# P.V of a two-layer graph network with V stationary in four column groups, row scales spread by matmuls

**Trace summary.** One profiled execution on the slowest core, in us unless ns is written; L12 is line 12 of the kernel. 1 busy time (PEld: TensorE's weight loads), 2 busy tenths in 40 slices (PEclk: granted clock), 3 DMA queues, 4 the chain that ended last, 5 costly groups with the idle time before them and its releaser, 6 DMA issues.

```text
span 2037.7 us, 49236 instructions
## 1 busy us (share of the span) xinstructions
PE 1773.6 (87%) x14594; PEld 1504.3 (74%) x14594; DVE 1674.8 (82%) x4945; ACT 820.6 (40%) x1937; POOL 1305.3 (64%) x1711
## 2 busy tenths in 40 slices
PE   5999999488888888888888888888888888888887
PEld 4888888477777777777777777777777777777775
DVE  5555555588899989888888888889998989998976
ACT  4555554133343333333333333334343334333332
POOL 3433433367777777777777777777777777777764
PEclk9999999788899998988888888899999899999877
DMA  4444443256565555555555555555555555555544
GB/s 171 144 139 144 139 139 104 73 112 120 120 123 120 121 118 119 118 118 117 118 119 119 117 119 117 118 118 124 119 120 118 119 118 124 119 119 119 119 84 94
DMA packets 599266, 244.48 MB, mean 120 GB/s; under 512 B 545906, under 2 KB 562290, under 8 KB 599154
## 3 DMA queue, kind: packets, MB, share of 16 engines
q1 hardware_dynamic: 599154, 243.38, 52.3%
HBM read 75.52 MB, written 33.55 MB: 54 GB/s over the span
## 4 chain that ended last, share of the span: by engine, by line
DVE 30%; PE 28%; issue 16%; POOL 3%; DVEq 2%; ACT 1%; DMA 0%; POOLq 0%; SPq 0%; ACTq 0%
PE ps_g L1216 10%; PE ps_g L1140 8%; DVE a L1006 6%; DVE nonzero L1014 6%; PE ps_s L1172 5%; DVE row_scale L1027 4%; DVE o_raw L1023 4%; PE ps_o L1187 3%; DVE least L1006 2%; DVE k L989 2%; PE ps_g L1125 2%; DVE q L987 2%; DVE v_rest L994 1%; POOL ln_scale L817 1%; DVE ot L1037 1%
## 5 line engine op out<-in xcount | busy, mean ns | idle before, releaser
L837 POOL TENSOR_TENSOR prob<-prob 128x512 f16<-128x512 f32 x512 | 600.9, 1174 | 44.4 <-issue 1.8
L903 ACT ACTIVATE prob<-a,least 128x256 f32<-128x256 f32 x1024 | 453.7, 502 | 389.5 <-DVE least L1006 388.4
L835 POOL TENSOR_SCALAR prob<-prob 128x512 f16<-128x512 f32 x512 | 316.2, 618 | 401.4 <-ACT prob L903 354.0
L1140 PE MATMUL ps_g<-h2t,attn_hi 128*128 128x256 f32 x2048 | 392.8, 319 | 63.1 <-DVE v_rest L994 46.0
L1140 PEld LDWEIGHTS ps_g<-h2t,attn_hi 128*128 128x128 f32 x2048 | 317.6, 215 | 85.3 <-DVE v_rest L994 50.8
L1006 DVE CUSTOM_DVE_ANT_0 a<-ps_s,bias 128x256 f32<-128x256 f32 x1024 | 370.5, 416 | 8.7 <-issue 3.8
L1014 DVE TENSOR_REDUCE nonzero<-a 128x2 f32<-128x512 f32 x512 | 343.1, 676 | 0.0
L1187 PE MATMUL ps_o<-v,pt 128*128 128x98 bf16 x4096 | 292.8, 220 | 8.9 <-DMA pt<-prob 8.1
L1172 PE MATMUL ps_s<-k,q 32*128 32x256 f32 x3072 | 273.5, 313 | 6.3 <-DVE k L989 2.5
L1187 PEld LDWEIGHTS ps_o<-v,pt 128*128 128x128 f16 x4096 | 224.7, 105 | 72.3 <-issue 52.9
L1172 PEld LDWEIGHTS ps_s<-k,q 32*128 32x128 f32 x3072 | 217.9, 202 | 47.2 <-issue 24.5
(11 more groups left out here) (110 smaller groups left out, 2566.8 us busy)
## 6 DMA issues: line engine op xcount, KB each, us to landing
x_in<-in_x SPq DMA_DIRECT2D x32, 512.0 KB, 4.4
out_t_scratch<-out_t SPq DMA_DIRECT2D x32, 512.0 KB, 3.0
h<-in_x SPq DMA_DIRECT2D x32, 512.0 KB, 5.5
out_t<-out_t_scratch SPq DMA_DIRECT2D x32, 512.0 KB, 4.4
out<-result SPq DMA_DIRECT2D x64, 256.0 KB, 2.3
adj_t_in<-in_adj_t SPq DMA_DIRECT2D x32, 256.0 KB, 3.3
adj_in<-in_adj SPq DMA_DIRECT2D x32, 256.0 KB, 5.6
pt<-prob SPq DMA_TRANSPOSE x512, 3.1
```

What stands on the lines that cost most here:

```text
L835: pool.tensor_scalar(prob16[:, h % 4, 0], prob[:, h % 2], 1.0, 1.0, ALU.mult, ALU.mult).then_inc(p_hi_ready, 1)
L837: pool.tensor_tensor(prob16[:, h % 4, 1], prob[:, h % 2], prob16[:, h % 4, 0], ALU.subtract).then_inc(p_lo_ready, 1)
L903: op = act.activation(prob[:, h % 2, t], a[:, h % 2, t], ACT.Exp, bias=least[:, h % 4, t:t + 1], scale=-1.0)
L1140: op = pe.matmul(ps_g[:, QK_BANK[t], w * N:(w + 1) * N], (attn_hi, attn_lo)[s][:, w * KT + k, t * P:(t + 1) * P], h2t[:, m, k], start=((s, ...
```

**Old kernel.**

| what | value |
|---|---|
| median of 3 runs (lowest, highest) | 2038.4 us (2038.18, 2039.16) |
| the profiled execution: its own time, its span | 2039.51 us, 2037.7 us |
| PE, PEld busy | 1773.6 us (87%), 1504.3 us (74%) |
| DVE busy | 1674.8 us (82%) |
| ACT, POOL busy | 820.6 us (40%), 1305.3 us (64%) |
| chain that ended last, by engine | DVE 30%, PE 28%, issue 16% |
| one graph in stage two (the same projection of two graphs starts at 1121.48 and at 1172.94 us) | 51.46 us |

**Reference program.**

```python
h = relu(layernorm(x)); x = x + gnn(h, adj)          # layer 1: routed expert, batch norm
h = relu(layernorm(x)); x = x + attention(h)         # layer 2
# attention, B=32, N=256, D=512, 16 heads, hd=32
q, k, v = split(h @ Wq.T), split(h @ Wk.T), split(h @ Wv.T)
a = einsum('bhnd,bhmd->bhnm', q, k) * D**-0.5 + 2 * adj
row_nonzero = any(a != 0, axis=-1)
p = softmax(where(row_nonzero, a, -inf)); p = where(isnan(p), 0, p)
o = einsum('bhnm,bhmd->bhnd', p, v)
return merge(o) @ Wo.T
```

**Patch.** P is now the moving operand and V the stationary one: for four heads at a time, each head's V part (32 columns) sits in its own column group, 12 matmuls of 256 columns per head add the two parts of P and the three of V in place in PSUM, and O comes out transposed, so that its transposes go. The row sum comes from the exponential (`accum_out`), in place of the column of ones. The row scales (one number per node and head) are brought into the transposed form by 16 matmuls with the identity per half graph (`spread_scales`), copied by ACT and multiplied in by DVE. The high part of P of the odd heads is made by ACT, that of the even heads by POOL; the subtraction for the low part of O moves from DVE to POOL. The transposed P has 8 slots in place of 4, `a` has 4 in place of 2; to make room, the inputs of the next graph and `result` have one buffer in place of two. The diff, cut to its core:

```diff
-VW = 3 * HD + 2
+VW = 3 * HD
+HH = H // 2
+QUAD = HPT
+PT_SLOTS = 2 * QUAD
+AS = 4
...
-AT_O = (13 + EARLY, 17 + EARLY)
+AT_PV = tuple(QUAD * c + QUAD - 1 for c in range(KT))
+AT_INVERSE = (5, 13)
+AT_SPREAD = (6, 14)
+AT_OT = (8, 16)
...
-GATHER_LATER = (5, 7, 9)
...
-    a = sb("a", [P, 2, NT, N])
-    least = sb("least", [P, 4, NT])
+    a = sb("a", [P, AS, NT, N])
+    row_inv = sb("row_inv", [P, 2, NT, HH])
+    row_scale = sb("row_scale", [P, 2, NT, HH])
     prob16 = sb("prob16", [P, 4, 2, NT, N], F16)
-    o_raw = sb("o_raw", [P, NT, 2, HD])
+    pt = sb("pt", [P, PT_SLOTS, 2, NT, NT, P], F16)
...
-    ps_o = ps("ps_o", [P, 2, 512])
+    ps_o = ps("ps_o", [P, 2, 2 * N])
+    ps_r = ps("ps_r", [P, 2, 2 * N])
...
         def transpose_prob(i, u, h):

             g = H * (2 * i + u) + h
-            if not isinstance(g, int) or g > 3:
-                wait_alone(sp, pv_in_psum, g - 3)
+            if h % QUAD == 0 and (not isinstance(g, int) or g >= PT_SLOTS):
+                wait_alone(sp, pv_in_psum, KT * (2 * i + u) + h // QUAD - 1)
             wait_alone(sp, p_lo_ready, g + 1)
-            sp.dma_start_transpose(pt[:, h % 4].rearrange("p c t m n -> p (c t m) n"),
-                                   prob16[:, h % 4].rearrange("p c t n -> p (c t n)")).then_inc(pt_landed[h % 4], 16)
+            slot_of = h % PT_SLOTS
+            sp.dma_start_transpose(pt[:, slot_of].rearrange("p c t m n -> p (c t m) n"),
+                                   prob16[:, h % 4].rearrange("p c t n -> p (c t n)")).then_inc(pt_landed[slot_of], 16)

...
         def split_prob(i, u, h):
-            g = H * (2 * i + u) + h
-            wait_past(pool, pt_landed[h % 4], 16 * (H // 4 * (2 * i + u) + h // 4))
-            wait_alone(pool, exp_ready, g + 1)
-            pool.tensor_scalar(prob16[:, h % 4, 0], prob[:, h % 2], 1.0, 1.0, ALU.mult, ALU.mult).then_inc(p_hi_ready, 1)
-            pool.wait_ge(p_hi_ready, g + 1)
+
+            b = 2 * i + u
+            g = H * b + h
+            if h % 2 == 0:
+                wait_past(pool, pt_landed[(h - 4) % PT_SLOTS], 16 * (2 * b + h // PT_SLOTS + (h % PT_SLOTS >= 4)))
+                wait_alone(pool, exp_ready, g + 1)
+                pool.tensor_scalar(prob16[:, h % 4, 0], prob[:, h % 2], 1.0, 1.0, ALU.mult, ALU.mult).then_inc(p_hi_pool, 1)
+                pool.wait_ge(p_hi_pool, HH * b + h // 2 + 1)
+            else:
+                wait_past(pool, pt_landed[(h - 4) % PT_SLOTS], 16 * (2 * b + h // PT_SLOTS + (h % PT_SLOTS >= 4)))
+                wait_alone(pool, p_hi_act, HH * b + h // 2 + 1)
             pool.tensor_tensor(prob16[:, h % 4, 1], prob[:, h % 2], prob16[:, h % 4, 0], ALU.subtract).then_inc(p_lo_ready, 1)
+
+        def ot_low(i, u, half):
+            n = 2 * (2 * i + u) + half
+            wait_alone(pool, ot_hi_ready, n + 1)
+            pool.tensor_tensor(ot[:, 1, 2 * half:2 * half + 2].rearrange("p k n -> p (k n)"), ot_raw[:, half],
+                               ot[:, 0, 2 * half:2 * half + 2].rearrange("p k n -> p (k n)").bitcast(F32),
+                               ALU.subtract).then_inc(ot_lo_ready, 1)

...
+            for half in range(2):
+                if s == AT_OT[half] + 1:
+                    ot_low(i, u, half)
...
+        def copy_scale(i, u, half):
+            n = 2 * (2 * i + u) + half
+            wait_past(act, ot_lo_ready, n - 1)
+            act.wait_ge(scale_in_psum, n + 1)
+            act.activation(ot_raw[:, half], ps_r[:, half], ACT.Copy).then_inc(scale_copied, 1)
+
         def ot_high(i, u, half):
             b = 2 * i + u
             wait_past(act, projected, NT * b)
-            act.wait_ge(ot_in_psum, 2 * b + half + 1)
-            act.activation(ot[:, 0, 2 * half:2 * half + 2], ps_g[:, half], ACT.Copy).then_inc(ot_hi_ready, 1)
+            act.wait_ge(ot_raw_ready, 2 * b + half + 1)
+            act.activation(ot[:, 0, 2 * half:2 * half + 2].rearrange("p k n -> p (k n)"), ot_raw[:, half],
+                           ACT.Copy).then_inc(ot_hi_ready, 1)

         def softmax_exp(i, u, h):
             g = H * (2 * i + u) + h
             wait_past(act, p_lo_ready, g - 1)
             act.wait_ge(biased_ready, g + 1)
             for t in range(NT):
-                op = act.activation(prob[:, h % 2, t], a[:, h % 2, t], ACT.Exp, bias=least[:, h % 4, t:t + 1], scale=-1.0)
+                op = act.activation(prob[:, h % 2, t], a[:, h % AS, t], ACT.Exp, bias=least[:, h % AS, t:t + 1], scale=-1.0,
+                                    accum_out=row_sum[:, u, h // HH, t, h % HH:h % HH + 1])
             op.then_inc(exp_ready, 1)
+
+        def prob_high(i, u, h):
+            b = 2 * i + u
+            wait_past(act, pt_landed[(h - 4) % PT_SLOTS], 16 * (2 * b + h // PT_SLOTS + (h % PT_SLOTS >= 4)))
+            act.wait_ge(exp_ready, H * b + h + 1)
+            act.activation(prob16[:, h % 4, 0], prob[:, h % 2], ACT.Copy).then_inc(p_hi_act, 1)

...
                 softmax_exp(*head)
+                if head[2] % 2 == 1:
+                    prob_high(*head)
             pieces(i, u, s + MID, last)
+            for half in range(2):
+                if s == AT_SPREAD[half] + 1:
+                    copy_scale(i, u, half)
+                if s == AT_OT[half]:
+                    ot_high(i, u, half)
...
         def add_bias(i, u, h):

             g = H * (2 * i + u) + h
-            wait_past(dve, exp_ready, g - 1)
-            wait_past(dve, nonzero_ready, g - 1)
+            wait_past(dve, exp_ready, g - AS + 1)
+            wait_past(dve, nonzero_ready, g - AS + 1)
             if h == 0:
                 dve.wait_ge(bias_ready, 2 * i + u + 1)
             wait_alone(dve, scores_in_psum, H // 2 * (2 * i + u) + h // 2 + 1)
             for t in range(NT):
-                op = dve.tensor_tensor_reduce(a[:, h % 2, t], ps_s[:, h % 2, t], bias[:, u, t], -1.0, BIG,
-                                              ALU.add, ALU.min, least[:, h % 4, t:t + 1])
+                op = dve.tensor_tensor_reduce(a[:, h % AS, t], ps_s[:, h % 2, t], bias[:, u, t], -1.0, BIG,
+                                              ALU.add, ALU.min, least[:, h % AS, t:t + 1])
             op.then_inc(biased_ready, 1)

...
-        def gather_two(i, u, c):
-
-            n = H // 2 * (2 * i + u) + c
+        def row_scales(i, u, half):
+
+            n = 2 * (2 * i + u) + half
+            heads = slice(HH * half, HH * half + HH)
+            dve.wait_ge(exp_ready, HH * (n + 1))
+            dve.reciprocal(row_inv[:, half], row_sum[:, u, half]).then_inc(row_inv_ready, 1)
+            dve.wait_ge(nonzero_ready, HH * (n + 1))
+            wait_past(dve, scale_in_psum, n - 1)
+            dve.wait_ge(row_inv_ready, n + 1)
+            dve.scalar_tensor_tensor(out=row_scale[:, half], in0=nonzero[:, u, :, heads], scalar=0.0, in1=row_inv[:, half],
+                                     op0=ALU.is_gt, op1=ALU.mult).then_inc(row_scale_ready, 1)
+
+        def ot_scaled(i, u, half):
+            n = 2 * (2 * i + u) + half
+            dve.wait_ge(scale_copied, n + 1)
             dve.wait_ge(pv_in_psum, 2 * (n + 1))
-            wait_past(dve, o_ready, n)
-            heads = ps_o[:, c % 2, 0:2 * NT * VW].rearrange("p (t h w) -> p (t h) w", t=NT, h=2)
-            dve.tensor_reduce(o_raw[:].rearrange("p t h d -> p (t h) d"),
-                              heads[:, :, 0:3 * HD].rearrange("p h (c d) -> p h d c", c=3), AX_X, ALU.add)
-            dve.reciprocal(row_sum[:].rearrange("p t h -> p (t h)"), heads[:, :, 3 * HD]).then_inc(o_raw_ready, 1)
-            dve.wait_ge(o_raw_ready, n + 1)
-            dve.scalar_tensor_tensor(out=row_scale[:], in0=nonzero[:, u, :, 2 * c:2 * c + 2], scalar=0.0, in1=row_sum[:],
-                                     op0=ALU.is_gt, op1=ALU.mult).then_inc(row_scale_ready, 1)
-            dve.wait_ge(row_scale_ready, n + 1)
-            if c == 0:
-                wait_past(dve, ot_in_psum, 2 * (2 * i + u))
-            dve.tensor_tensor(o[:, :, 2 * c:2 * c + 2], o_raw[:], row_scale[:].unsqueeze(3).to_broadcast([P, NT, 2, HD]),
-                              ALU.mult).then_inc(o_ready, 1)
-
-        def ot_low(i, u, half):
-            dve.wait_ge(ot_hi_ready, 2 * (2 * i + u) + half + 1)
-            dve.tensor_tensor(ot[:, 1, 2 * half:2 * half + 2].rearrange("p k n -> p (k n)"), ps_g[:, half],
-                              ot[:, 0, 2 * half:2 * half + 2].rearrange("p k n -> p (k n)").bitcast(F32),
-                              ALU.subtract).then_inc(ot_lo_ready, 1)
+            dve.tensor_tensor(ot_raw[:, half], ps_o[:, half], ot_raw[:, half], ALU.mult).then_inc(ot_raw_ready, 1)

...
-            for behind in range(2):
-                if (head := head_at(i, u, s - behind, last)) and head[2] % 2 == 1 and behind == (head[2] in GATHER_LATER):
-                    gather_two(head[0], head[1], head[2] // 2)
+            for half in range(2):
+                if s == AT_INVERSE[half]:
+                    row_scales(i, u, half)
```

(142 more changed lines are left out.)

19 lines of the change are left out of this document (6 added, 13 removed).

**Forecast.** With DVE relieved, PE was to be the bound: 51.5 + 1.5 (P.V) + 1.0 (spreading scales) - 4.5 (idle time) = 49.5 us a graph, 64 us less over 32 graphs. Forecast 1974 us, range 1910 to 2070 us.

**After the run.** New time over old: 1.0335, so slower.

The changed kernel takes 2107.36 us (median of 4 runs, 2105.66 to 2109.03), the one before 2038.78 us beside it: a ratio of 1.0335, 95% interval 1.0317 to 1.0353, so 3.4% slower. 1974 us was forecast. From one graph to the next stage two takes 53.33 us on average instead of 50.83 (starts of the transposes back from the transposed layout, between 500 and 1900 us of each trace). From the first of these starts to the last of the 32, 1635.8 us pass instead of 1565.1: the 70.7 us more are the whole loss, 69.5 us between the two profiled executions.

The account below looks back on a forecast made before the run.

Parts of the forecast that it names:

- DVE is the fuller engine, and PE's short waits queue behind its work: Stage two before the change: DVE busy 541.58 of 600 us, PE 525.47; PE's idle 6.4 us a graph mostly awaits DVE's results.
- roughly 33: DVE's busy time in us a graph once the gather, 14.1 us a graph, is off it; DVE then no longer bounds.
- Of PE's 6.4 us of idle time 4.5 were to go: PE in stage two: of 6.4 us idle a graph, 4.5 us was expected to go with DVE relieved.
- The wait for the layer norm was to stay, as PE has less to do there: PE's wait at the layer norm was to remain, outside the 4.5 us expected to go; no size of its own given.
- The low part of O on POOL: POOL loses eight copies and gains two subtractions a graph, one kind moved from DVE, and stays under 38 us.
- P.V in four column groups: New P.V on PE: 48 rounds of four matmuls at 0.11 to 0.18 us, 5 to 9 us a graph, about 1.5 more.
- The forecast's rival, each matmul at 75 ns: P.V matmuls keep the scores' 75 ns: 14.4 us a graph, 9 more, 2214 us in all; chance of slower 0.24.
- Spreading the scales, perhaps 1 us more than O's transposes: On PE, spreading the row scales costs perhaps 1 us a graph more than the transposes of O did.

**Why the prediction was wrong.**

**The cause of the loss.** The kernel got 3.4% slower because PE idles 9.1 us a graph instead of 6.3, while the rest of its time stayed at 44 us. The old P.V went one head at a time (0.36 us each), and with the pieces of O's transposes it stood between V's, Q/K's and Wo's projections and the next one that needs their PSUM bank evicted. The change joins four heads into one piece of 1.4 us, placed by the number of the head, and drops O's transposes; the places where PE waits for an eviction or for the layer norm are left with nothing to do. Moving a single such piece (heads 8 to 11) from slot 11 to slot 13, into the wait behind V's projection, took the changed kernel from 2107.4 to 2020.5 us; PE's idle time fell from 9.1 to 6.8 us a graph. Three placings altered together (row scales earlier, low part of O on DVE, heads 0 to 3 in the layer-norm gap) brought it to 2036.5 us, level with the kernel before, and all four to 1938.3 us. No operation was added or taken out in any of these; one went from POOL to DVE. With all four a graph takes 5.5 us less than in the changed kernel: 4.2 us of it is idle time, and 1.3 us is PE's own work, at a mean granted clock of 0.99 instead of 0.96.

**DVE is the fuller engine, and PE's short waits queue behind its work: right in kind.** In the kernel before, with only the gather cut to two short sums (8.9 us a graph less on DVE), the time fell to 1942.8 us (ratio 0.954). PE's waits for V's eviction, for `x` and for `k` ahead of Wo fell from 3.1 to 0.6 us a graph. Those ahead of the layer norm's two transposes did not fall (3.2 and 3.5 us). DVE's share in the changed kernel fell from 90% to 63%, 33.8 us a graph where roughly 33 was forecast.

**Of PE's 6.4 us of idle time 4.5 were to go: the step that failed.** None went; PE's idle time rose by 2.8 us, from 6.3 to 9.1 a graph. Even with the old P.V in place, in the kernel with the gather cut, only 2.1 us went (6.3 to 4.2). The forecast counted what the relief of DVE takes off the waits, and not what PE had been doing until each of them. The wait for V's eviction is what is left of ACT's copy, DVE's subtraction and its queue after PE has run out of other work. The change shortened the queue and took the other work away, and the wait stayed at 1.4 us. With the queue shortened and the old P.V kept it was 0.25 us; with the queue shortened and four heads of P.V put behind V's projection it was gone.

**The wait for the layer norm was to stay, as PE has less to do there: right, but it grew, and that was left out of the sum.** The old wait of 1.9 us for `h` became one of 3.4 us for the row scales, which sit behind the layer norm on DVE. With the spread put behind the transposes 3.0 us of it stayed, as a wait for `h`; with four heads of P.V and the spread in the gap, 0.5 us. That alone was not the loss: with the row scales a slot earlier the kernel took 2095.7 us, ratio 1.0317 after 1.0335, intervals overlapping, since the wait for head 11's transposed P rose from 30.7 to 53.8 us over 1400.

**The low part of O on POOL: taken as free, since POOL had room.** It is the last operation ahead of the second half of the projection with Wo. On POOL it begins 0.88 us after ACT's copy ends, as a subtraction of P stands in front of it; put back on DVE it began 0.04 us after, and that gave 27 us by the ratios (1.0203 after 1.0335). Its own length was no part of that: 1.29 us on POOL and 1.28 on DVE on average. The 0.68 us that DVE took in the kernel before was with one input in PSUM.

**P.V in four column groups: right.** A group of 48 matmuls takes 1.42 us at full clock (1136.06 to 1137.48 in the trace), 0.118 us for a round of four of 256 columns, at the low end of the forecast 0.11 to 0.18. At that clock it is 5.7 us a graph against 5.4. The Trainium skill ("TensorE: Matmul & The Clock Gate", section "Measured speedup vs the span model") has matmuls in different tiles run side by side at some 4 ns for each further one; by it a round of four would be about the length of one matmul, and the trace agrees: one untiled 256-column matmul of the projections takes 0.12 us as well (the two from 1143.43 to 1143.67 us). The forecast's rival, each matmul at 75 ns, fell: that the time went to its side is no merit of it.

**Spreading the scales, perhaps 1 us more than O's transposes: right.** 1.01 us for a half at full clock, 2.0 us a graph, against 0.9 us for O's transposes. It appears as 32 matmuls a half, twice those of the source.

**The clock is no part of the loss.** The mean granted clock rose from 0.92 to 0.96. Before, 1139.4 to 1149.0 us ran at 0.50, the 1.2 GHz level, behind a wait of 2.02 us; after, 1121 to 1127 us did, behind one of 3.45 us. That stretch holds the spread and a P.V (1.94 and 2.75 us instead of 1.08 and 1.49), about 2 us a graph. PE was busy for 8.80 us of the old stretch and 6.00 us of the new one; half of the difference, 1.4 us a graph, is an estimate of what the clock gave back, a term that the sum did not have. It is as much as the new P.V and the spread added (0.3 and 1.1 us), which accounts for PE's own work staying at 44 us.

**Open.** Putting the high part of P back on POOL gave 0.4% (2100.4 us, ratio 1.0297 after 1.0335), and the intervals overlap. The single buffers of the inputs and of the result were not tried by themselves; no engine's wait between 500 and 1900 us is put down to a load or a store in the changed kernel, and the kernel that is 5% faster than the one before has them too. How much of the loss each missing filler holds isn't additive: removing one wait let another grow in five of the nine kernels.

**What to carry to other kernels.**

On an engine that works in order, an independent piece of work is worth what it hides, not only what it lasts: before pieces are joined or dropped, list the waits that stand next to them. When a busy engine is relieved, ask of each wait on it how much is its queue and how much is the bare chain of copy and subtraction, and keep fillers as long as that chain. When an operation moves to an engine with room, look at what stands in front of it there at that moment: POOL was busy 64% of the time in the changed kernel (382.74 of 600 us), and the operation still began 0.88 us late. A joined piece has to be placed anew, at the longest wait and not at the number of its last input; here one such move was worth 4% and all of them 8%.

**What the runs showed of the hardware.**

Four column groups with weights of 128x32 and moving operands of 256 columns overlap fully: 30 ns a matmul, its weight load included. The change from 128x128 tiles and back costs at most 0.1 us each way: the piece starts 0.56 us after the last two 512-column matmuls began, which take 0.47 us by themselves, and where a projection follows it (in the kernel with heads 8 to 11 at slot 13), that begins 1.48 us after it, instead of the 1.42 us where scores follow.

DVE's subtraction for O's low part (128x512) took 676 ns with one input in PSUM, in the kernel before, and 1278 ns with both in SBUF, in the changed kernel with that operation put back on DVE (means from 1000 to 1500 us). POOL ran a subtraction beside it there, and no run separates that from the place of the inputs.

The row sum out of the exponential isn't free on ACT: each of the 1024 has a read of the accumulator behind it.

```profile
L930 ACT ACTIVATION_READ_ACCUMULATOR prob<-a,least 128x1 f32 x1024 | 194.6, 190 | 0.0
```

About half of each overlaps the next exponential (starts at 1114.14, 1114.65 and 1115.14 us; in the kernel before four exponentials took 1.71 us, so 0.43 each, here 0.50).

DVE's `h` of the layer norm (128x512, one input) takes 1275 ns after the change and took 826 before. What differs is what POOL starts just ahead of it: a subtraction with two inputs after, the one-input copy for P's high part before. With that copy back on POOL for every head, the one edit of that run, POOL starts a copy there again and `h` takes 789 ns. POOL and DVE in the changed kernel, then DVE's group in the run with the copy back (busy us, mean ns, idle before):

```profile
1118.87 1.16 POOL L851 TENSOR_TENSOR prob<-prob 128x512 f16<-128x512 f32 x1
```

```profile
1119.03 1.27 DVE L1013 TENSOR_SCALAR h<-x,ln_scale,ln_shift 128x512 f32<-128x512 f32 x1 [1.47 <-POOL ln_shift L827]
```

```profile
L1007 DVE TENSOR_SCALAR h<-x,ln_scale,ln_shift 128x512 f32<-128x512 f32 x10 | 7.9, 789 | 14.6 <-POOL ln_shift L827 14.6
```

Half a microsecond of that lies in the chain of the layer norm and may be part of the 0.4% by which that run was faster; that it is, no run shows by itself.
